# Attention rounds of a two-layer transformer kernel: the order of the next pair's projections and weight transposes

## The chip, the cores and the metric

One core of a Trainium2 chip runs the whole program. The time is device microseconds of one execution. The kernel before takes 734.81 us (median of 3 runs, 733.37 to 735.15).

## The reference

Two layers on 1024 tokens of width 256. The part that matters here is the first layer: causal attention with 16 heads of width 128, beside it a feed-forward network (FFN) with ternary weights.

```python
x = L0_attn_x
xn = _layernorm(x, axis=-1)
x = x + _L0_attn_ref(xn, W_K, W_Q, W_V, W_O) + _L0_ffn_ref(xn, w_fc, w_proj)
...
def _L0_attn_ref(x, W_K, W_Q, W_V, W_O):
    k = jnp.einsum('ihd,bpd->biph', W_K, x)
    q = jnp.einsum('ihd,bpd->biph', W_Q, x)
    v = jnp.einsum('ihd,bpd->biph', W_V, x)
    scores = jnp.einsum('biph,biqh->biqp', k, q)
    mask = jnp.tril(jnp.ones((pos, pos), dtype=x.dtype))
    masked = scores * mask - 1e10 * (1.0 - mask)
    attn = jax.nn.softmax(masked / jnp.sqrt(d_head), axis=-1)
    z = jnp.einsum('biqp,biph->biqh', attn, v)
    z_flat = jnp.transpose(z, (0, 2, 1, 3)).reshape(b, pos, -1)
    return jnp.einsum('df,bqf->bqd', W_O, z_flat)
...
def _L0_ffn_ref(x, w_fc, w_proj):
    h = bitlinear(x, w_fc)
    h = jax.nn.gelu(h, approximate=False)
    return bitlinear(h, w_proj)
```

`bitlinear` normalises a row, quantises it by its maximum and multiplies it with ternary weights. The second layer (a decay attention and a mixture of experts) comes after the part that the change touches.

## The kernel before

**Rounds.** The 16 heads are worked off as 8 pairs, one attention round each. Seven rounds are one loop (`Round` ROUND), the last one is written out by its own lists (LAST), since it does work for the second layer in place of preparing a next pair. Each round also takes one of the 8 tiles of 128 tokens through the FFN. Every value is held as a high and a low part: ScalarE copies a PSUM bank to the high part in SBUF, VectorE subtracts that from the bank and gets the low part. A product is three matmuls (high by high, low by high, high by low; `three`, L1432 to L1435).

**Steps.** A round has 16 softmax steps, 8 row tiles for each of the two heads, the longest row tile first (so steps 7 and 15 have the shortest and step 8 the longest). In step s TensorE does the scores of s, the transposes of the probabilities of step s-3, and then what BESIDE lists for s. ScalarE in step s copies out what TensorE finished beside step s-1 (`finished`, `high`), then the high part of the transposed probabilities of s-3, then the exponential of s; in step 7 the exponential goes first (EXP_FIRST). VectorE in step s does the row maximum of s, the reciprocal of the row sums of s-1, the low parts of what was finished beside s-1 (`low`), and the low part of the transposed probabilities of s-3; in steps 6 and 9 these low parts go ahead of the row maximum (LOWS_FIRST). POOL divides the probabilities by their sums. TensorE does the scores of step s into one of two buffers `sc`, the probability transposes into the two banks `tp`, and everything beside the steps into the two banks `gp`, which are banks 0 and 1 of the lists; after the last step (the tail, AFTER) the banks `tp` serve too, as banks 2 and 3.

**Names.** Q and K with pair member and column half (K01: keys of the first head of the pair, second 512 tokens), V0 to V3 the values of a quarter of the tokens, AV with member and half the products of probabilities and values, O0 to O3 the output projection, Wq, Wk, Wv, Wo the four 128x128 transposes of a weight's raw tile, each copied to `wT_q` and so on. FT turns the quantised FFN row tile `xq_tile` (two transposes, into `fxT`), F0 and F1 are the first FFN product with the GELU, `ffn` steps 0 to 3 on VectorE normalise and quantise that row `h`, H0 and H1 turn it, FP is the second product. Q10, K10, K11, Q11 belong to the pair of the round; Wq, Wk, Wv and, in the tail, K01, Q00, K00, Q01 already to the next one.

**Banks.** TILE_BANKS and BANKS give each name its bank. Before TensorE writes one, `free` makes it wait for the last reader of the name that had the bank before:

```python
before = r.order.before[name]
if before in r.order.read_by_dve:
    pe.wait_ge(g_lo, r.read(before))
elif before:
    pe.wait_ge(g_hi, r.acted(before))
```

`g_lo` counts VectorE's low parts in the order of the names. AV01 is done in three parts in steps 8 to 10 and holds its bank all the time; only its first part waits for the bank. SP loads ahead: `prefetch` waits for Wo, FT, Wq and Wv in that order, and issues a load behind each of them.

Of the kernel before, what the change touches and what calls it, by code (L numbers as in the profile page):

```python
# [74 lines left out]
def transformer_kernel(nc, x, w_k, w_q, w_v, w_o, w_fc, w_proj, qkv_w, qkv_norm_w, proj_w, proj_norm_w, norm_w, decay,  # L75
# [12 lines left out]
    H1, D1 = decay.shape[0], D // decay.shape[0]  # L88
# [6 lines left out]
    with ctx:  # L95
# [35 lines left out]
        for a in range(2):  # L131
            if a:
# [198 lines left out]
        DVE_READS = ("XT", "W", "Q", "K", "V", "AV", "FT", "H", "GM", "GN", "GT", "T4", "T5", "T6", "T7", "O", "FP", "E")  # L331
        START = Order(XT + ["Wq", "Wk", "Q00", "Q01", "Wv", "GM", "K00", "K01"] + T8 + ["GN"], ACT_READS, DVE_READS, 2)

        BESIDE = {0: ["V0"], 1: ["Q10"], 2: ["K10"], 3: ["V1"], 4: ["K11"], 5: ["Q11"], 6: ["V2", "Wo"],
# [3 lines left out]

        WITH_TILES = ["V0", "Q10", "K10", "V1", "K11", "Q11", "V2", "Wo", "V3", "AV01", "FT", "AV00", "Wq", "Wk",
                      "Wv", "AV11"]  # L340
        TILE_BANKS = [0, 1, 0, 1, 0, 1, 0, 1, 1, 0, 0, 1, 0, 1, 0, 1]

        LOWS_FIRST = (6, 9)


        EXP_FIRST = (7,)
        SUMS_LAST = (3, 6)
        AFTER = ["F0", "F1", "K01", "Q00", "K00", "Q01", "O2", "AV10", "O3", "O0", "H0", "H1", "O1", "FP"]

        FFN_STEPS = {"Q00": 1, "O2": 2, "AV10": 3}  # L350

        LAST_BESIDE = {**BESIDE, 13: ["E0"], 14: ["F0", "F1"], 15: ["E1", ("AV11", 0, 2)], 16: ["E2", ("AV11", 2, 4)],
                       17: ["E3"], 18: ["E4", "E5", ("AV11", 4, 6), ("AV11", 6, 8)]}
        LAST_TILES = ["V0", "Q10", "K10", "V1", "K11", "Q11", "V2", "Wo", "V3", "AV01", "FT", "AV00", "E0", "F0", "F1", "E1",
                      "E2", "E3", "E4", "E5", "AV11"]
        LAST_TILE_BANKS = [0, 1, 0, 1, 0, 1, 0, 1, 1, 0, 0, 1, 4, 0, 5, 4, 6, 7, 4, 0, 1]
        AFTER_LAST = ["AV10", "O2", "O3", "TQ0", "TQ1", "H0", "H1", "O0", "O1", "TQ2", "TP", "GT", "FP"]
        BANKS_LAST = [5, 2, 3, 6, 7, 0, 4, 1, 5, 2, 3, 4, 6]
        NAMES = WITH_TILES + AFTER
        BANKS = TILE_BANKS + [0, 2, 3, 1, 0, 2, 3, 1, 0, 2, 3, 1, 0, 2]  # L360
        ROUND = Order(NAMES, ACT_READS, DVE_READS, BANKS)
        LAST = Order(LAST_TILES + AFTER_LAST, ACT_READS, DVE_READS, LAST_TILE_BANKS + BANKS_LAST)
        banks4 = [gp[0], gp[1], tp[0], tp[1]]
# [74 lines left out]
        def finished(s, r):  # L438

            table = LAST_BESIDE if r.order is LAST else BESIDE  # L440
            names = [x_ if isinstance(x_, str) else x_[0] for x_ in table.get(s, ())
# [60 lines left out]
        def _(sp):  # L502
# [45 lines left out]
            def prefetch(u, r, more):  # L548
                for name in WITH_TILES:

                    load = {"FT": load_xq, "Wo": load_q, "Wq": load_o}.get(name)
                    if load or (name == "Wv" and more):
                        sp.wait_ge(g_ready, r.ready(name))
                    if load:
                        load(u + 1)
                    elif name == "Wv" and more:
                        load_kv(u + 2)
                store_tern1(u)
                load_raw1(u + 1)
# [267 lines left out]
        def _(act):  # L827
            def high(names, r):

                for name in names:  # L830
                    act.wait_ge(g_ready, r.ready(name))
                    if name in ("F0", "F1"):
                        c = int(name[1])

                        nc.scalar.activation(chunk(h, c), r.bank(name)[:], ACT.Gelu, scale=ngamma[:, 0:1]).then_inc(g_hi, 1)
                        continue
                    dst = place(name)[0]
                    if name == "GT":
                        act.wait_ge(gate_zero, 1)
                    if name[0] == "U" or name[:2] in ("TQ", "TP"):  # L840
                        nc.scalar.activation(dst, r.bank(name)[:].bitcast(BF16)[:, 0:CH].rearrange("p (a b) -> p a b", a=2),
                                             ACT.Copy).then_inc(g_hi, 1)
                        continue
                    nc.scalar.activation(dst, as_shape(r.bank(name), dst), ACT.Copy,  # L844
                                         scale=SCALE if name[0] == "Q" else 1.0).then_inc(g_hi, 1)
# [19 lines left out]
            def heads(u, r):  # L865
                for s in range(2 * NT):
                    if s in EXP_FIRST:
                        exp(u, s)
                    if s >= 1 and (r is not last_round or s < 2 * NT - 1):
                        high(finished(s - 1, r), r)  # L870
                    if s >= LAG:
                        high_p(u, s - LAG)
                    if s not in EXP_FIRST:
                        exp(u, s)
                if r is last_round:
                    high(finished(2 * NT - 2, r), r)
                high(finished(2 * NT - 1, r), r)
                for s in range(2 * NT - LAG, 2 * NT):
                    high_p(u, s)
                    high(finished(s + LAG, r), r)  # L880
# [37 lines left out]
            with act.Fori(0, PAIRS - 1) as u:  # L918
                r = attention_round(u)
                heads(u, r)  # L920
                high([x_ for x_ in AFTER if x_ in ROUND.read_by_act], r)
            u, r = PAIRS - 1, last_round
# [80 lines left out]
        def _(dve):  # L1003
# [174 lines left out]
            def ffn(u, r, k):  # L1178

                def did(ins, k):  # L1180
                    ins.then_inc(ffn_step, 1)

                def after(k):
                    dve.wait_ge(ffn_step, FSTEPS * u + k)

                if k == 0:
                    dve.wait_ge(g_hi, r.acted("F1"))
                    for c in range(2):
                        did(nc.vector.bn_stats(hstats[:, c, :], chunk(h, c)), 1 + c)
                    after(2)  # L1190

                    dve.sem_inc(dve_waits, 1)
                    did(nc.vector.bn_aggr(hmv[:], hstats[:].rearrange("p a b -> p (a b)")), 3)
                    after(3)
                    did(nc.vector.tensor_scalar(hrow[:, 0:1], hmv[:, 1:2], EPS_BIT, None, ALU.add), 4)
                elif k == 1:
                    dve.wait_ge(ffn_pow, u + 1)
                    did(nc.vector.tensor_scalar(h[:], h[:], hmv[:, 0:1], hrow[:, 0:1], ALU.subtract, ALU.mult), 5)
                elif k == 2:
                    after(5)  # L1200
                    did(nc.vector.tensor_reduce(hrow[:, 1:2], h[:], AX.X, ALU.max, apply_absolute_value=True), 6)
                    after(6)
                    did(nc.vector.reciprocal(hrow[:, 2:3], hrow[:, 1:2]), 7)
                    after(7)
                    did(nc.vector.tensor_scalar(hrow[:, 3:4], hrow[:, 2:3], QB, None, ALU.mult), 8)
                    did(nc.vector.tensor_scalar(hrow[:, 4:5], hrow[:, 1:2], 1.0 / QB, None, ALU.mult), 9)
                elif k == 3:
                    after(9)
                    did(nc.vector.tensor_scalar(h[:], h[:], hrow[:, 3:4], QB, ALU.mult, ALU.min), 10)
                    after(10)  # L1210
                    did(nc.vector.tensor_scalar(h[:], h[:], -QB, hrow[:, 4:5], ALU.max, ALU.mult), 11)
# [10 lines left out]
            with dve.Fori(0, PAIRS - 1) as u:  # L1222
                r = attention_round(u)
                heads(u, r)
                ffn(u, r, 0)
                for name in [x_ for x_ in AFTER if x_ in ROUND.read_by_dve]:
                    if name == "FP":
# [183 lines left out]
        def _(pe):  # L1411
# [36 lines left out]
            def project(name, r):  # L1448
                a, c = int(name[1]), int(name[2])
                g = free(r, name)  # L1450
                w = wT[name[0].lower()]
                if name[1:] == "00":

                    pe.wait_ge(g_lo, r.read("W" + name[0].lower()))
                for k in range(KT):
                    last = three(g[:], [v[:, k, a * P:(a + 1) * P] for v in w],
                                 [v[:, k, c * CH:(c + 1) * CH] for v in xnT], k == 0, k == KT - 1)
                last.then_inc(g_ready, 1)
# [108 lines left out]
            def beside(u, r, s):  # L1567
                for x_ in (LAST_BESIDE if r is last_round else BESIDE).get(s, ()):
                    if not isinstance(x_, str):
# [54 lines left out]
            def after_heads(u, r):  # L1624
                for name in AFTER_LAST if r is last_round else AFTER:
                    if name[0] in "QK":
# [227 lines left out]
```

## Time and profile before

| what | us |
|---|---|
| median of 3 runs | 734.81 |
| profiled execution | 734.97 |
| its span | 733.2 |
| TensorE matmuls busy | 686.2 (94%) |
| VectorE busy | 519.5 (71%) |
| ScalarE busy | 379.0 (52%) |
| POOL busy | 196.8 (27%) |
| mean granted TensorE clock | 0.978 of full |

The span runs from the first to the last instruction; some 1.8 us lie around it. Of the span some 39 us are preparation, then come eight attention rounds, and the second layer takes the rest from about 580 us on. A clock of 1.00 is 2.4 GHz, 0.50 is 1.2 GHz. In the rows, PE is TensorE, DVE is VectorE, ACT is ScalarE. A matmul's end is modelled, and the next one starts before it: the pace of TensorE is read from start to start. A tile's name comes without its number, so gp stands for both of its banks; `raw_q` also holds the raw output weights.

### The profile page before, as it was taken

To read this page: it belongs to the slowest core of one execution; us is meant where nothing else is said; L and a number is where in the kernel's file an instruction comes from. 1 tells how busy PE (TensorE), PEld (TensorE's weight loads), DVE (VectorE), ACT (ScalarE), POOL (GpSimd) and SP (SyncE) were. 2 spreads that over 40 slices of the span, in tenths; PEclk is the share of its full clock that TensorE was granted. 3 is DMA by queue.
4 is the path that set the end of the run, shared out by engine and by line. 5 is a ranking of instruction groups with operands and counts; after the bars stand their busy time and mean duration, and the time that the engine had idled before them with its cause. 6 is when DMAs were issued, how large, how long until landed. Compare 5 with 4: busy or idle time off the path is not lost.

```text
span 733.2 us, 13872 instructions
## 1 busy us (share of the span) xinstructions
PE 686.2 (94%) x4418; PEld 603.9 (82%) x4418; DVE 519.5 (71%) x1164; ACT 379.0 (52%) x832; POOL 196.8 (27%) x305
## 2 busy tenths in 40 slices
PE   3699999999999999999999999999999795899997
PEld 2478888878888888888788888888887774899997
DVE  5776778667876777776677767776767983775774
ACT  3546646563764466455637654664558571322322
POOL 2324202310430133023103411330233382411313
PEclk9779999999999999999999999999999998899999
DMA  8400200010001001000200010010033019854230
GB/s 286 158 1 16 62 1 0 14 61 0 14 19 42 0 14 60 1 0 14 61 0 3 18 54 0 14 32 0 1 80 91 12 46 213 216 89 63 51 51 22
DMA packets 40253, 34.49 MB, mean 47 GB/s; under 512 B 4994, under 2 KB 39074, under 8 KB 39970
## 3 DMA queue, kind: packets, MB, share of 16 engines
q1 hardware_dynamic: 40226, 34.15, 18.2%
q8 instruction: 15, 0.25, 0.2%
q14 instruction: 12, 0.10, 0.0%
HBM read 24.18 MB, written 9.96 MB: 47 GB/s over the span
## 4 chain that ended last, share of the span: by engine, by line
PE 82%; DVE 9%; ACT 3%; issue 2%; DMA 2%; SPq 1%; POOL 1%; DVEq 0%; ACTq 0%
PE gp L1433 11%; PE gp L1435 11%; PE gp L1434 11%; PE tp L1439 9%; PE sc L1488 6%; PE sc L1483 5%; PE sc L1484 5%; PE sc L1772 4%; PE gp L1439 3%; PE tp L1433 3%; PE tp L1435 2%; PE tp L1434 2%; PE tp L1557 2%; DMA qk_scratch<-stagh 1%; PE sc L1486 1%
## 5 line engine op out<-in xcount | busy, mean ns | idle before, releaser
L691 POOL TENSOR_SCALAR prob<-prob,rinv 128x1024 f32<-128x1024 f32 (+7 forms) x128 | 95.9, 751 | 208.2 <-DVE rinv L1130 208.2
L852 ACT ACTIVATE prob<-sc,nmax 128x1024 f32<-128x1024 f32 (+7 forms) x128 | 95.4, 745 | 86.6 <-DVE nmax L1125 86.6
L1125 DVE TENSOR_REDUCE nmax<-sc 128x1 f32<-128x1024 f32 (+7 forms) x128 | 96.5, 754 | 54.9 <-PE sc L1488 53.8
L1439 PE MATMUL tp<-ident,prob 128*128 128x128 f32 x576 | 83.4, 274 | 4.2 <-DVE pT1l L1138 3.5
L1439 PEld LDWEIGHTS tp<-ident,prob 128*128 128x128 f32 x576 | 67.9, 141 | 12.7 <-DVE pT1l L1138 5.4
L861 ACT ACTIVATE pT1h<-tp 128x512 fp32r<-128x512 f32 (+3 forms) x128 | 59.4, 517 | 26.6 <-PE tp L1439 26.6
L1138 DVE TENSOR_TENSOR pT1l<-tp,pT1h 128x512 fp32r<-128x512 f32 (+3 forms) x128 | 69.1, 581 | 2.9 <-ACT pT1h L861 2.5
L1433 PE MATMUL gp<-pT1h,vh 128*128 128x512 f32 (+2 forms) x128 | 50.0, 391 | 0.7
L861 ACT ACTIVATE pT0h<-tp 128x512 fp32r<-128x512 f32 (+1 forms) x64 | 27.4, 439 | 41.2 <-PE tp L1439 40.9
L1434 PE MATMUL gp<-pT1l,vh 128*128 128x512 f32 (+2 forms) x128 | 46.0, 360 | 0.0
L1435 PE MATMUL gp<-pT1h,vl 128*128 128x512 f32 (+2 forms) x128 | 45.9, 359 | 0.0
L1138 DVE TENSOR_TENSOR pT0l<-tp,pT0h 128x512 fp32r<-128x512 f32 (+1 forms) x64 | 30.2, 480 | 15.4 <-ACT pT0h L861 15.4
L1433 PE MATMUL gp<-wT_vh,xnTh 128*128 128x256 f32 x128 | 37.9, 296 | 0.0
L1435 PE MATMUL gp<-wT_vh,xnTl 128*128 128x256 f32 x128 | 36.6, 286 | 0.0
L1434 PE MATMUL gp<-wT_vl,xnTh 128*128 128x256 f32 x128 | 36.6, 286 | 0.0
L712 POOL TENSOR_TENSOR xrow<-xrow,half 128x1 f32<-128x1 f32 x8 | 4.5, 559 | 118.3 <-DVE xrow L1104 118.3
L1483 PE MATMUL sc<-kT1h,qT1h 128*128 128x512 f32 (+4 forms) x96 | 34.7, 362 | 0.0
L1071 DVE TENSOR_TENSOR vl<-gp,vh 128x512 fp32r<-128x512 f32 x32 | 21.8, 681 | 17.5 <-ACT vh L844 17.5
L1483 PE MATMUL sc<-kT0h,qT0h 128*128 128x512 f32 (+4 forms) x96 | 34.1, 356 | 0.0
L1488 PE MATMUL sc<-kT0h,qT0l 128*128 128x512 f32 (+4 forms) x96 | 33.5, 403 | 0.0
L1484 PE MATMUL sc<-kT0l,qT0h 128*128 128x512 f32 (+4 forms) x96 | 33.1, 347 | 0.0
L1488 PE MATMUL sc<-kT1h,qT1l 128*128 128x512 f32 (+4 forms) x96 | 32.9, 397 | 0.0
(500 smaller groups left out, 2063.3 us busy)
## 6 DMA issues: line engine op xcount, KB each, us to landing
qk_scratch<-stagh SPq DMA_DIRECT2D x16, 256.0 KB, 3.3
st_q<-qk_scratch SPq DMA_DIRECT2D x16, 192.0 KB, 5.0
st_k<-qk_scratch SPq DMA_DIRECT2D x16, 192.0 KB, 5.2
raw_q<-in_L_attn_W_Q_dram SPq DMA_DIRECT2D x8, 256.0 KB, 2.8
raw_k<-in_L_attn_W_K_dram SPq DMA_DIRECT2D x8, 256.0 KB, 2.7
raw_v<-in_L_attn_W_V_dram SPq DMA_DIRECT2D x8, 256.0 KB, 3.0
raw_q<-in_L_attn_W_O_dram SPq DMA_DIRECT2D x8, 256.0 KB, 2.6
qk_scratch<-stagl SPq DMA_DIRECT2D x8, 256.0 KB, 3.2
```

The lines of the kernel that those rows point to most:

```text
L691: nc.gpsimd.tensor_scalar(prob[s % 4][:, 0:w], prob[s % 4][:, 0:w], rinv[:, s % 4:s % 4 + 1], 1.0, ALU.mult, ALU.mult).then_inc(pn_done, 1)
L852: nc.scalar.activation(prob_view(prob[s % 4], TILE[s]), score_view(sc[s % 2], TILE[s]), ACT.Exp, bias=nmax[:, s % 4:s % 4 + 1], accum_out= ...
L861: nc.scalar.activation(pT[i // 4][0][:, 4 * b:4 * b + w, q:q + P], tp[(TG[s] + b) % 2][:, 0:w * P].rearrange("p (j q) -> p j q", q=P), ACT ...
L1125: nc.vector.tensor_reduce(nmax[:, s % 4:s % 4 + 1], score_view(sc[s % 2], i), AX.X if i < 4 else AX.XY, ALU.max, negate=True).then_inc(max ...
L1138: nc.vector.tensor_tensor(pT[i // 4][1][:, 4 * b:4 * b + w, q:q + P], tp[(TG[s] + b) % 2][:, 0:w * P].rearrange("p (j q) -> p j q", q=P), ...
L1433: mm(out, lhs[0], rhs[0], start=start, stop=False, **kw)
L1434: mm(out, lhs[0], rhs[1], start=False, stop=False, **kw)
L1435: return mm(out, lhs[1], rhs[0], start=False, stop=stop, **kw)
L1439: last = nc.tensor.transpose(g[:, k * P:(k + 1) * P], b, idn)
L1483: mm(sc[s % 2][:, b, 0:wd], ql[0], kT[a][0][:, k0:k0 + wd], start=True, stop=False)
L1484: mm(sc[s % 2][:, b, 0:wd], ql[0], kT[a][1][:, k0:k0 + wd], start=False, stop=False)
L1488: last = mm(sc[s % 2][:, b, 0:wd], ql[1], kT[a][0][:, k0:k0 + wd], start=False, stop=True)
```

## The change

In the looped rounds the key weights of the next pair (Wk) and the FFN row tile (FT) are turned beside step 7, which had nothing beside it, instead of steps 14 and 12. Query weights (Wq) go from step 13 to step 14. The next pair's K01, so far in the tail, is done beside step 13. The bank lists follow: Wk takes bank 0 after V2, FT bank 1 after Wo, V3 bank 1 after FT, AV01 bank 0 after Wk, AV00 bank 1 after V3, K01 bank 0, Wq bank 1, Wv bank 0, AV11 bank 1; the tail's banks move up by one name. In the last round FT moves to step 7 as well; there is no Wk or K01 there. A projection of keys or queries for the first head now waits for its weights' low part in both halves, not just in the first.

```diff
         BESIDE = {0: ["V0"], 1: ["Q10"], 2: ["K10"], 3: ["V1"], 4: ["K11"], 5: ["Q11"], 6: ["V2", "Wo"],
+                  7: ["Wk", "FT"],
                   8: [("AV01", 0, 2), "V3", ("AV01", 2, 4)], 9: [("AV01", 4, 6)], 10: [("AV01", 6, 8)],
-                  11: [("AV00", 0, 2)], 12: ["FT", ("AV00", 2, 4)], 13: ["Wq"], 14: ["Wk"],
+                  11: [("AV00", 0, 2)], 12: [("AV00", 2, 4)], 13: ["K01"], 14: ["Wq"],
                   15: ["Wv", ("AV11", 0, 2)], 16: [("AV11", 2, 4)], 18: [("AV11", 4, 6), ("AV11", 6, 8)]}
-        WITH_TILES = ["V0", "Q10", "K10", "V1", "K11", "Q11", "V2", "Wo", "V3", "AV01", "FT", "AV00", "Wq", "Wk",
+        WITH_TILES = ["V0", "Q10", "K10", "V1", "K11", "Q11", "V2", "Wo", "Wk", "FT", "V3", "AV01", "AV00", "K01", "Wq",
                       "Wv", "AV11"]
-        TILE_BANKS = [0, 1, 0, 1, 0, 1, 0, 1, 1, 0, 0, 1, 0, 1, 0, 1]
+        TILE_BANKS = [0, 1, 0, 1, 0, 1, 0, 1, 0, 1, 1, 0, 1, 0, 1, 0, 1]
...
-        AFTER = ["F0", "F1", "K01", "Q00", "K00", "Q01", "O2", "AV10", "O3", "O0", "H0", "H1", "O1", "FP"]
+        AFTER = ["F0", "F1", "Q00", "K00", "Q01", "O2", "AV10", "O3", "O0", "H0", "H1", "O1", "FP"]
...
-        LAST_TILES = ["V0", "Q10", "K10", "V1", "K11", "Q11", "V2", "Wo", "V3", "AV01", "FT", "AV00", "E0", "F0", "F1", "E1",
+        LAST_TILES = ["V0", "Q10", "K10", "V1", "K11", "Q11", "V2", "Wo", "FT", "V3", "AV01", "AV00", "E0", "F0", "F1", "E1",
                       "E2", "E3", "E4", "E5", "AV11"]
-        LAST_TILE_BANKS = [0, 1, 0, 1, 0, 1, 0, 1, 1, 0, 0, 1, 4, 0, 5, 4, 6, 7, 4, 0, 1]
+        LAST_TILE_BANKS = [0, 1, 0, 1, 0, 1, 0, 1, 1, 1, 0, 1, 4, 0, 5, 4, 6, 7, 4, 0, 1]
...
-        BANKS = TILE_BANKS + [0, 2, 3, 1, 0, 2, 3, 1, 0, 2, 3, 1, 0, 2]
+        BANKS = TILE_BANKS + [0, 2, 3, 1, 0, 2, 3, 1, 0, 2, 3, 1, 0]
...
-                if name[1:] == "00":
+                if a == 0:

                     pe.wait_ge(g_lo, r.read("W" + name[0].lower()))
```

## Rows read from the trace of the kernel before

**Rows 1.** Windows, pair 3's round: each engine's busy us (instructions), clock, DMA

```profile
245.54:313.40 67.86, 66.77 (x429) 58.00 (x427) 49.20 (x105) 38.94 (x83) 15.79 (x22) 1.00 0.06 20
```

**Rows 2.** Timeline, steps 7 and 8, TensorE: start, length, engine, line, out<-in, [idle before]

```profile
265.93 0.37 PE L1488 MATMUL sc<-kT0h,qT0l 128*128 128x256 f32 x1
...
266.49 0.48 PE L1483 MATMUL sc<-kT1h,qT1h 128*128 128x512 f32 x1
...
267.55 0.71 PE L1488 MATMUL sc<-kT1h,qT1l 128*128 128x512 f32 x2
...
268.47 0.47 PE L1433 MATMUL gp<-pT1h,vh 128*128 128x512 f32 x1
```

**Rows 3.** Timeline, the same steps, ScalarE and VectorE

```profile
267.02 0.59 ACT L844 ACTIVATE vh<-gp 128x512 fp32r<-128x512 f32 x1
...
267.64 0.69 DVE L1071 TENSOR_TENSOR vl<-gp,vh 128x512 fp32r<-128x512 f32 x1 [0.95 <-ACT vh L844]
...
268.25 0.68 DVE L1071 TENSOR_TENSOR wT_ol<-gp,wT_oh 128x512 fp32r<-128x512 f32 x1
...
269.44 1.21 DVE L1125 TENSOR_REDUCE nmax<-sc 128x1 f32<-128x1024 f32 x1
...
270.64 0.54 DVE L1138 TENSOR_TENSOR pT0l<-tp,pT0h 128x384 fp32r<-128x384 f32 x1
```

**Rows 4.** Timeline, steps 13 to 15, TensorE

```profile
285.14 0.65 PE L1439 MATMUL gp<-ident,raw_q 128*128 128x128 f32 x4 [0.47 <-DVE fxTl L1071]
...
286.86 0.60 PE L1439 MATMUL gp<-ident,raw_k 128*128 128x128 f32 x4
287.21 0.36 PE L1483 MATMUL sc<-kT1h,qT1h 128*128 128x256 f32 x1
...
288.33 0.66 PE L1439 MATMUL tp<-ident,prob 128*128 128x128 f32 x4 [0.39 <-DVE pT1l L1138]
...
289.52 0.49 PE L1433 MATMUL gp<-pT1h,vh 128*128 128x512 f32 x1
```

**Rows 5.** Timeline, steps 13 to 15, VectorE

```profile
284.60 0.41 DVE L1071 TENSOR_TENSOR fxTl<-gp,fxTh 128x256 fp32r<-128x256 f32 x1
...
288.69 0.69 DVE L1071 TENSOR_TENSOR wT_kl<-gp,wT_kh 128x512 fp32r<-128x512 f32 x1
```

**Rows 6.** Timeline, the tail: TensorE, POOL and VectorE

```profile
296.85 0.39 PE L1433 MATMUL tp<-xnTh,wT_kh 128*128 128x512 f32 x1
...
298.24 0.39 PE L1433 MATMUL gp<-xnTh,wT_qh 128*128 128x512 f32 x1
...
300.32 0.57 POOL L731 TENSOR_TENSOR hrow<-hrow,half 128x1 f32<-128x1 f32 x1 [9.34 <-DVE hrow L1195]
...
301.39 0.80 DVE L1198 TENSOR_SCALAR h<-h,hmv,hrow 128x1024 f32<-128x1024 f32 x1
...
304.55 1.21 DVE L1201 TENSOR_REDUCE hrow<-h 128x1 f32<-128x1024 f32 x1
...
307.91 0.75 DVE L1211 TENSOR_SCALAR h<-h,hrow 128x1024 f32<-128x1024 f32 x1
...
308.79 0.60 PE L1439 MATMUL tp<-ident,h 128*128 128x128 f32 x4
```

**Rows 7.** Timeline, TensorE in the preparation and in the second layer

```profile
24.79 0.79 PE L1433 MATMUL gp<-xnTh,wT_kh 128*128 128x512 f32 x1 [0.21 <-DVE wT_vl L1071]
...
27.94 0.47 PE L1434 MATMUL gp<-xnTl,wT_kh 128*128 128x512 f32 x1
...
586.12 1.07 PE L1439 MATMUL gp<-ident,x 128*128 128x128 f32 x8 [3.04 <-DVE x L1268]
...
615.09 1.10 PE L1742 MATMUL sc<-st_q,st_k 128*128 128x256 f32 x4 [1.93 <-DMA st_k<-qk_scratch]
```

**Rows 8.** Windows of 1 us after the two waits; the clock is the third last column

```profile
586.00:587.00 1.00, 0.88 (x8) 0.86 (x8) 0.40 (x3) 0.21 (x1) 0.89 (x2) 1.00 0.00 0
...
616.00:617.00 1.00, 1.00 (x5) 1.00 (x5) 0.00 (x0) 0.00 (x0) 0.00 (x0) 0.50 1.25 171
```

More of the change, by code:

```diff
@@ L332, in transformer_kernel @@
         START = Order(XT + ["Wq", "Wk", "Q00", "Q01", "Wv", "GM", "K00", "K01"] + T8 + ["GN"], ACT_READS, DVE_READS, 2)
-        BESIDE = {0: ["V0"], 1: ["Q10"], 2: ["K10"], 3: ["V1"], 4: ["K11"], 5: ["Q11"], 6: ["V2", "Wo"],
+        BESIDE = {0: ["V0"], 1: ["Q10"], 2: ["K10"], 3: ["V1"], 4: ["K11"], 5: ["Q11"], 6: ["V2", "Wo"], 7: ["Wk", "FT"],
                   8: [("AV01", 0, 2), "V3", ("AV01", 2, 4)], 9: [("AV01", 4, 6)], 10: [("AV01", 6, 8)],
[1 row of a table removed]
[1 row of a table added]
                   15: ["Wv", ("AV11", 0, 2)], 16: [("AV11", 2, 4)], 18: [("AV11", 4, 6), ("AV11", 6, 8)]}
-        WITH_TILES = ["V0", "Q10", "K10", "V1", "K11", "Q11", "V2", "Wo", "V3", "AV01", "FT", "AV00", "Wq", "Wk",
+        WITH_TILES = ["V0", "Q10", "K10", "V1", "K11", "Q11", "V2", "Wo", "Wk", "FT", "V3", "AV01", "AV00", "K01", "Wq",
                       "Wv", "AV11"]
-        TILE_BANKS = [0, 1, 0, 1, 0, 1, 0, 1, 1, 0, 0, 1, 0, 1, 0, 1]
+        TILE_BANKS = [0, 1, 0, 1, 0, 1, 0, 1, 0, 1, 1, 0, 1, 0, 1, 0, 1]
         LOWS_FIRST = (6, 9)
```

## The prediction

> **What bounds the kernel now.** I read the page's engine shares first, where TensorE is by far the busiest. A busy share can hide pauses, so I looked at one round next: of the 67.86 us of pair 3 TensorE is busy for 66.77, at full clock [rows 1]; the six rounds from pair 1 on are as long to 0.05 us. An attention round is a stream of TensorE instructions almost without gaps, and whatever makes TensorE wait is paid in full. Then I followed that round in order of time, TensorE beside VectorE and ScalarE. The reader should look for the places where TensorE takes over a bank, or a tile, just as its last user is done: AV01 at 268.47 in step 8 [rows 2], Wq at 285.14, the transposes at 288.33 and AV11 at 289.52 in steps 13 to 15 [rows 4], H0 at 308.79 in the tail [rows 6]. The change touches all of them.
>
> **Steps 7 and 8: Wk and FT, the term that decides.** Step 7 had nothing beside its scores. Before, TensorE ends the transposes of step 4's probabilities and goes on to the scores of step 8 at 266.49 [rows 2]. After, Wk stands there, and by the bank list it takes bank 0, whose last user is V2. When is V2 read out? That chain begins at the scores of step 7, whose last matmul ends at 265.93 + 0.37 = 266.30 [rows 2]: row maximum on VectorE, exponential on ScalarE (which does it ahead of the copies in step 7), V2's high copy from 267.02, its low part on VectorE from 267.64 to 268.33 [rows 3]. From an end on VectorE to the waiting TensorE instruction it takes 0.13 us (FT's low part ends at 284.60 + 0.41 = 285.01 [rows 5], Wq starts at 285.14 [rows 4]). So Wk starts at 268.46 instead of 266.49: **1.97 us idle**. Its four transposes take 0.35 (286.86 to 287.21 [rows 4]), up to 268.81. FT takes bank 1, whose last user Wo is read out at 268.25 + 0.68 = 268.93 [rows 3], so FT starts at 269.06, another 0.25 idle. Its two transposes take half of Wk's, 0.17. The scores of step 8 start at 269.23, 2.74 late.
>
> TensorE runs in order: all of step 8 is queued behind these waits, and so is VectorE's row maximum of step 8. The scores and the three transposes behind them take 268.47 - 266.49 = 1.98 [rows 2], so AV01 could start at 271.21. But AV01 writes bank 0 too and now waits for Wk's low part, which VectorE's order puts behind the row maximum and the reciprocal of step 8. The scores' last matmul ends 267.55 + 0.71 - 266.49 = 1.77 after their first starts [rows 2], at 271.00. VectorE starts its next low part 270.64 - 269.44 = 1.20 after it starts the row maximum [rows 3], and Wk's takes 0.69 as V2's does: 272.20 to 272.89. AV01 starts at 273.02, **1.81 us idle**. Against 268.47 that is +4.55, of which 0.52 is work that leaves other steps. V3 takes bank 1 after FT, whose low part of 0.41 ends near 273.3, ahead of V3 at 274.5: no price. What could shorten the chain is ScalarE, but its copy of Wk can start at 269.1 and is done 2.5 us before VectorE asks. I give the term 0.2 us either way.
>
> **Steps 12 to 15.** FT (0.17) leaves step 12, Wk (0.35) leaves step 14, Wq goes from 13 to 14, K01 comes to 13. K01 is six matmuls, 296.85 to 298.24 = 1.39 [rows 6]. It waits for nothing: AV01 left bank 0 in step 10, its weights are there since 272.9. Before, TensorE pauses for FT's low part (0.47), for a low part of the probabilities (0.39) [rows 4] and before AV11, where Wk's low part ends at 288.69 + 0.69 [rows 5] and AV11 starts 0.14 later, though at 0.35 for each four transposes from 288.33 it could have started near 289.05. That makes some 1.3 us. After, VectorE has the same list in steps 14 and 15, with K01's low part in the place of Wq's and Wq's in that of Wk's, each on 512 columns; and its inputs are no earlier, since K01's 1.39 fills the pauses. So Wq's low part comes out where Wk's did, near 288.7, and AV11 starts at 289.5 again. VectorE sets the end of this stretch, which therefore stays **as long as before** though it holds 1.39 - 0.52 = 0.87 more work. Bounds: +0.9 if no pause shrinks, and 0.87 - 1.3 = -0.4 if all do. I take 0.
>
> **The tail.** K01 leaves it: -1.39 as long as nothing else is late. Next in line is the FFN's row: VectorE ends it at 307.91 + 0.75 = 308.66, and H0 starts at 308.79 [rows 6], with no slack at all. But the row moves too. POOL's power ends at 300.32 + 0.57 = 300.89; the row is normalised only at 301.39 [rows 6], because the low parts of K01 and Q00 go first, and one of them leaves: 301.02. Then normalising (0.80), two low parts and an output read (0.61 each, as from 267.64 to 268.25 [rows 3]) lead to the maximum at 303.65 instead of 304.55; their inputs come 1.39 earlier. From there to the row's end it was 4.11, or less where it holds a wait: done by 307.76, H0 by 307.89, against a TensorE that is free at 307.40. So 0 to 0.5 is lost; I take 0.2, **-1.2** for the tail, bounds -1.39 and 0 (the row doesn't move). In the new bank order V0 still waits for the last read of the round before, and step 0's scores for the same read as now: the seam of the rounds is free.
>
> **Queues.** SP waits for Wo, FT, Wq, Wv in that order in both kernels. FT's row is loaded some 13 us earlier, Wo's raw weights some 2 us later and most of a round ahead of their use. VectorE ends the quantised row in step 3, ahead of FT in step 7. POOL's list is untouched. All of it costs nothing.
>
> **The last pair** has no Wk or K01 here: FT alone waits for Wo, 2.74 - 0.17 = +2.6; its AV01 takes V2's bank and doesn't wait.
>
> **Sum.** Per looped round +4.55 + 0 - 1.2 = +3.35; by the bounds 4.35 - 0.4 - 1.39 = +2.6 to 4.75 + 0.9 = +5.7. Seven rounds +23.5, with the last +26.1. The profiled execution took 734.97 (span 733.2, 1.8 around it): **761.1** at full clock. The median of the runs, 734.81, is 0.16 lower.
>
> **The clock.** The rounds run at 2.4 GHz. Elsewhere in this trace the granted clock fell to 0.50, the level of 1.2 GHz, about long waits: after 1.93 us of waiting at 615.09 [rows 7] it was 0.50 from 616 on [rows 8]. After 3.04 us at 586.12 [rows 7] it still stood at 1.00 [rows 8]. At the lower level 512-column matmuls start every 0.45 us (seven from 24.79 to 27.94 [rows 7]) instead of 0.23 (six in 1.39 [rows 6]), so a fall that lasts for such seven matmuls costs 7 x 0.22 = 1.5 us. There are 15 new waits of 1.8 to 2.2 us; none or all of them with a fall gives 0 to 23 us. The rows speak for both, so I take a fall at half of the eight first, longer waits: +6.0. The forecast is 761.1 + 6.0 - 0.2 = **766.9**. The Trainium skill, "TensorE: Matmul & The Clock Gate", section "Why this matters for your kernels", only asks that idle gaps of more than about 3 us be avoided. By it none of these waits would lower the clock, and the sum would end at 761. The row of 1.93 us speaks against that.
>
> **Rivals.** (a) The clock holds throughout: 761. For it the 586.12 row, against it 615.09. This is where the skill's rule would end. (b) It falls at every wait: 761.1 + 15 x 1.5 = 784; for and against it the same two rows, and 15 of 15 is much. (c) Only the first wait is real, because Wk's low part gets in before AV01 asks: 761 - 7 x 1.81 = 748. Against it: VectorE's order is written out. (d) **Faster**: the low parts of V2, Wo and Wk are over before TensorE asks. It decides at V2's end by 266.36 instead of 268.33. Then the tail's gain is left: 734.8 - 7 x 1.2 = 726. Against it: the chain begins at scores that TensorE itself ends at 266.30. The Trainium skill, "Perfetto Trace Analysis", section "Optimization Strategy", reads a gap that repeats on the engine that should be saturated as a sign that the next tile may find no room; the trace of before has no such gap in step 7, and no run here shows it yet.
>
> **Chances and range.** Forecast 0.54, a 0.27, b 0.10, c 0.04, d 0.03, some balance within the noise 0.02. About 0.3% is what measuring this kernel can tell from no change: faster 0.03, same 0.02, slower 0.95. The range begins where case a has its lower bounds, 735 + 7 x 2.6 + 2.4 = 756, less 1 for the durations that I carried over, and reaches most of the way to b: 755 to 782.
>
> **What would show it.** Right: in every looped round TensorE idle by some 2 us before the transposes of raw_k, released by vl; 0.25 before xq_tile by wT_ol; 1.8 before AV01's first matmul by wT_kl; the waits on fxTl gone; K01 between the transposes of step 10 and the scores of step 14; rounds of 71 us, and slices at 0.50 behind step 7 in some. Wrong: no wait on vl in step 7 (then d), pauses of steps 13 to 15 gone (the sum is then too high by up to 2 us), a longer wait of H0 for h (the tail then gives less).

## The result and the profile after

The changed kernel takes **764.62 us** (median of 4 runs, 762.73 to 765.28) against 734.51 for the kernel before beside it: a ratio of 1.041 [1.0385, 1.043], slower. The forecast was 766.9, its range 755 to 782. The profiled execution took 764.49, its span is 762.7.

The list of TensorE's waits, of the kernel after: who was waited for, us in total, times, longest.

```profile
PE gp L1439 <- DVE vl L1071: 12.1, 7, 1.7
PE gp L1433 <- DVE wT_kl L1071: 10.5, 7, 1.6
...
PE tp L1439 <- DVE pT1l L1138: 3.1, 8, 0.4
...
PE gp L1439 <- DVE wT_ol L1071: 2.2, 1, 2.2
```

Before, no wait of the looped rounds but those of 0.47 for fxTl and 0.39 for pT1l reached 0.3 us by its bracket [rows 4]. Now the two largest entries are seven waits each, one per looped round: Wk's bank for V2's low part, AV01's bank for Wk's low part. The wait for fxTl is gone, the one for pT1l is still there, and the last pair has one for wT_ol.

Pair 4 (counted from 0) and pair 5, windows over a whole round: length, busy us of PE, PEld, DVE, ACT and POOL (instructions), clock, DMA.

```profile
328.30:399.25 70.95, 66.93 (x428) 58.02 (x427) 49.19 (x105) 39.19 (x83) 15.77 (x22) 1.00 0.06 19
399.25:471.52 72.27, 68.52 (x429) 58.98 (x427) 49.20 (x105) 39.20 (x83) 15.77 (x22) 0.98 0.06 19
```

Against [rows 1] a round at full clock has the same TensorE work and 3.1 us more of standing still. Pair 5 has the same waits and 1.3 us more, at a mean clock of 0.98: there the clock fell. TensorE in steps 7 and 8 of pair 4, the timeline (columns as in [rows 2]):

```profile
348.88 0.60 PE L1439 MATMUL tp<-ident,prob 128*128 128x128 f32 x4
351.21 0.65 PE L1439 MATMUL gp<-ident,raw_k 128*128 128x128 f32 x4 [1.73 <-DVE vl L1071]
351.81 0.43 PE L1439 MATMUL gp<-ident,xq_tile 128*128 128x128 f32 x2
352.00 0.48 PE L1483 MATMUL sc<-kT1h,qT1h 128*128 128x512 f32 x1
...
353.60 0.49 PE L1439 MATMUL tp<-ident,prob 128*128 128x128 f32 x3
355.74 0.49 PE L1433 MATMUL gp<-pT1h,vh 128*128 128x512 f32 x1 [1.65 <-DVE wT_kl L1071]
```

In the kernel before the same four transposes are followed by the scores of step 8 after 0.36 (266.49 [rows 2]):

```profile
266.13 0.60 PE L1439 MATMUL tp<-ident,prob 128*128 128x128 f32 x4
```

By that pace the transposes from 348.88 would be done at 349.24; Wk starts 1.97 later. The brackets say a little less, since they count from a modelled end. VectorE in the same steps shows what it was doing meanwhile:

```profile
350.39 0.69 DVE L1071 TENSOR_TENSOR vl<-gp,vh 128x512 fp32r<-128x512 f32 x1 [0.94 <-ACT vh L844]
351.00 0.68 DVE L1071 TENSOR_TENSOR wT_ol<-gp,wT_oh 128x512 fp32r<-128x512 f32 x1
...
353.80 1.23 DVE L1125 TENSOR_REDUCE nmax<-sc 128x1 f32<-128x1024 f32 x1 [1.52 <-PE sc L1488]
...
355.01 0.67 DVE L1071 TENSOR_TENSOR wT_kl<-gp,wT_kh 128x512 fp32r<-128x512 f32 x1
```

V2's low part waits for ScalarE's copy, which stands behind the exponential of step 7; Wk's low part stands behind a row maximum whose scores TensorE itself could only start after the first wait. VectorE is idle for 1.52 us just ahead of that row maximum.

Steps 13 to 15 of pair 4 on TensorE, with K01 in them, answer to [rows 4]:

```profile
369.48 0.37 PE L1433 MATMUL gp<-pT0h,vh 128*128 128x256 f32 x1
...
371.51 0.47 PE L1433 MATMUL gp<-xnTh,wT_kh 128*128 128x512 f32 x1
...
374.00 0.60 PE L1439 MATMUL gp<-ident,raw_q 128*128 128x128 f32 x4
...
375.47 0.66 PE L1439 MATMUL tp<-ident,prob 128*128 128x128 f32 x4 [0.39 <-DVE pT1l L1138]
375.96 0.60 PE L1439 MATMUL gp<-ident,raw_v 128*128 128x128 f32 x4
376.66 0.50 PE L1433 MATMUL gp<-pT1h,vh 128*128 128x512 f32 x1
```

VectorE there, and the same row maximum in the kernel before:

```profile
373.66 0.42 DVE L1125 TENSOR_REDUCE nmax<-sc 128x1 f32<-128x256 f32 x1 [0.38 <-PE sc L1488]
...
375.84 0.69 DVE L1071 TENSOR_TENSOR wT_ql<-gp,wT_qh 128x512 fp32r<-128x512 f32 x1
```

```profile
286.45 0.41 DVE L1125 TENSOR_REDUCE nmax<-sc 128x1 f32<-128x256 f32 x1
```

AV11 still starts 0.13 behind a low part, now Wq's (376.66 for 375.84 + 0.69). But VectorE has waited 0.38 for scores that stand behind K01 on TensorE; before, it had no such wait.

The tail's row on VectorE and H0 on TensorE, against 307.91 and 308.79 [rows 6]:

```profile
393.71 0.75 DVE L1211 TENSOR_SCALAR h<-h,hrow 128x1024 f32<-128x1024 f32 x1
```

```profile
394.61 1.04 PE L1439 MATMUL tp<-ident,h 128*128 128x128 f32 x8
```

Counted from AV11's start, the row ends at 17.80 (before 19.14), H0 starts at 17.95 (before 19.27): row and reader moved together.

**The clock.** Windows of 1 us about the first wait of pair 4 and of pair 5:

```profile
351.00:352.00 1.00, 0.79 (x6) 0.61 (x7) 1.00 (x3) 0.43 (x2) 1.00 (x2) 1.00 0.01 2
352.00:353.00 1.00, 1.00 (x6) 0.65 (x5) 0.28 (x1) 0.78 (x2) 0.92 (x2) 1.00 0.00 0
...
422.00:423.00 1.00, 0.83 (x7) 0.66 (x7) 1.00 (x3) 0.43 (x2) 1.00 (x2) 1.00 0.00 0
423.00:424.00 1.00, 1.00 (x5) 0.82 (x4) 0.23 (x1) 0.73 (x2) 0.92 (x2) 0.52 0.00 0
424.00:425.00 1.00, 1.00 (x5) 0.48 (x4) 0.00 (x0) 0.00 (x0) 0.02 (x1) 0.50 0.43 102
425.00:426.00 1.00, 1.00 (x4) 0.70 (x4) 0.00 (x0) 0.00 (x0) 0.00 (x0) 0.50 0.12 29
426.00:427.00 1.00, 0.62 (x4) 0.27 (x2) 0.93 (x1) 0.34 (x1) 0.00 (x0) 0.78 0.00 0
```

The wait is the same in both, 1.73 by its bracket. In pair 5 the clock drops to 0.50 (1.2 GHz) about a microsecond after TensorE has taken up work again, and is back at 1.00 by 427. That happens in pairs 1, 2, 3, 5 and in the last, behind the first wait each time.

### The profile page after: what moved, and what is told of

Same layout as the page of the kernel before. It is cut to its first block, busy times and chain, and to the rows that moved or that the text cites. A ratio compares the mean times of both kernels' runs of the same rounds, so it can differ in the third digit from the quotient of the medians.

```text
span 762.7 us, 13888 instructions
## 1 busy us (share of the span) xinstructions
PE 692.6 (91%) x4418; PEld 606.6 (80%) x4418; DVE 519.6 (68%) x1164; ACT 381.2 (50%) x832; POOL 196.9 (26%) x305
## 4 chain that ended last, share of the span: by engine, by line
PE 79%; DVE 11%; issue 3%; ACT 3%; DMA 2%; SPq 1%; POOL 1%; DVEq 0%; ACTq 0%
PE gp L1433 11%; PE gp L1435 11%; PE gp L1434 11%; PE tp L1439 8%; PE sc L1488 6%; PE sc L1484 5%; PE sc L1483 5%; PE sc L1772 4%; PE gp L1439 3%; PE tp L1433 2%; PE tp L1435 2%; PE tp L1434 2%; PE gp L1557 2%; DMA qk_scratch<-stagh 1%; PE sc L1486 1%
## 5 line engine op out<-in xcount | busy, mean ns | idle before, releaser
L1439 PEld LDWEIGHTS tp<-ident,prob 128*128 128x128 f32 x576 | 69.5, 143 | 11.9 <-DVE pT1l L1138 4.1
L1433 PEld LDWEIGHTS gp<-pT1h,vh 128*128 128x128 f32 x128 | 24.2, 189 | 17.4 <-DVE wT_kl L1071 12.6
L1488 PE MATMUL sc<-kT1h,qT1l 128*128 128x512 f32 (+4 forms) x96 | 35.5, 426 | 0.0
L1484 PE MATMUL sc<-kT1l,qT1h 128*128 128x512 f32 (+4 forms) x96 | 34.8, 364 | 0.0
```

The costliest lines, as they stand in the source:

```text
L1433: mm(out, lhs[0], rhs[0], start=start, stop=False, **kw)
L1439: last = nc.tensor.transpose(g[:, k * P:(k + 1) * P], b, idn)
L1484: mm(sc[s % 2][:, b, 0:wd], ql[0], kT[a][1][:, k0:k0 + wd], start=False, stop=False)
L1488: last = mm(sc[s % 2][:, b, 0:wd], ql[1], kT[a][0][:, k0:k0 + wd], start=False, stop=True)
```

## The experiments

Since each round repeats to 0.1 us, all runs can be read by one table: a looped round at full clock, cut by TensorE's start times at step 8's scores, AV01, AV00's second part (its first 256-column matmul) and AV11.

| kernel | to step 8 | to AV01 | to AV00 | to AV11 | tail | round |
|---|---|---|---|---|---|---|
| before | 20.94 | 1.98 | 13.92 | 7.11 | 23.90 | 67.85 |
| after | 23.70 | 3.74 | 13.74 | 7.18 | 22.59 | 70.95 |
| e1 copies first | 22.11 | 1.84 | 13.72 | 7.18 | 22.52 | 67.37 |
| e2 Wk's low part first | 23.70 | 1.83 | 13.72 | 7.18 | 22.57 | 69.00 |
| e3 Wk in step 9 | 20.90 | 1.98 | 14.38 | 7.84 | 22.54 | 67.64 |
| e4 K01 in the tail | 23.67 | 3.74 | 13.72 | 6.45 | 23.88 | 71.46 |
| e5 wait filled | 23.71 | 3.74 | 13.72 | 7.18 | 22.58 | 70.93 |
| e6 exponential behind | 22.65 | 3.74 | 13.73 | 7.18 | 22.53 | 69.83 |
| e7 before, with orders | 20.94 | 1.85 | 13.92 | 7.11 | 23.88 | 67.70 |
| e8 FT in step 11 | 20.94 | 1.99 | 14.39 | 7.17 | 22.53 | 67.02 |
| e9 e1, K01 in the tail | 22.12 | 1.85 | 13.70 | 6.45 | 23.89 | 68.00 |
| e10 e8 with orders | 20.95 | 1.85 | 14.39 | 7.18 | 22.56 | 66.93 |

**e1, copies first.** My theory was that the loss is the read-out of two banks; the rival, that the moved work itself or the bank lists cost it. The changed kernel with other orders on ScalarE and VectorE in steps 7 and 8:

```diff
-        LOWS_FIRST = (6, 9)
+        LOWS_FIRST = (6, 7, 8, 9)
-        EXP_FIRST = (7,)
+        EXP_FIRST = ()
```

> The changed kernel, with another order on ScalarE and VectorE alone: in step 7 ScalarE copies V2 and Wo before the exponential, and in steps 7 and 8 VectorE takes the low parts before the row maximum. TensorE's program is untouched. Bank theory (the loss is three waits for low parts): V2's low part is over at 266.7 of the old time scale instead of 268.3, Wk waits 0.35 instead of 1.97 us, AV01 does not wait; AV01 starts 1.1 us later than in the kernel before instead of 4.5, the clock does not fall in the rounds, 731 to 737 us. Rival (the six transposes ahead of step 8's scores make its softmax chain late, whatever the banks do): no gain, 758 to 765 us.

Measured: 732.08 us, 0.9967 [0.9954, 0.998]. Steps 7 and 8 of the same pair, TensorE:

```profile
332.10 0.60 PE L1439 MATMUL tp<-ident,prob 128*128 128x128 f32 x4
332.83 0.65 PE L1439 MATMUL gp<-ident,raw_k 128*128 128x128 f32 x4
333.43 0.43 PE L1439 MATMUL gp<-ident,xq_tile 128*128 128x128 f32 x2
333.62 0.48 PE L1483 MATMUL sc<-kT1h,qT1h 128*128 128x512 f32 x1
...
335.21 0.49 PE L1439 MATMUL tp<-ident,prob 128*128 128x128 f32 x3
335.46 0.48 PE L1433 MATMUL gp<-pT1h,vh 128*128 128x512 f32 x1
```

Of the first wait 0.37 is left (332.83 for 332.46), of the second nothing. The whole loss, and a little more, hangs on when two banks are read out. The work, its place and the banks are those of the changed kernel.

**e2, Wk's low part first**, one half of that: `LOWS_FIRST = (6, 8, 9)`, nothing else.

> The changed kernel, with VectorE's low parts of Wk and FT ahead of the row maximum in step 8 and nothing else. Bank theory: the wait of Wk for V2 stays at 1.7 us by the profile, the wait of AV01 for Wk's low part goes (7 x 1.8 = 12.7 us), the clock still falls in some rounds: 751 to 755 us. Rival (one stall that only moves: what TensorE does not wait for in step 8 it waits for later in the round): 760 to 765 us.

Measured: 748.84 us, 1.0206 [1.0185, 1.0227], below both. The second wait is gone (1.83 for 3.74 in the table), so rival c of the prediction falls: in the changed kernel it is real. It was worth 1.95 a round with the order that takes it away, of which e7 shows 0.13 to be the order's own. The time is lower than expected because the clock fell in two looped rounds and the last pair, not in four and the last.

**e3, Wk beside step 9.** FT and Wk leave step 7 altogether; K01 stays beside step 13.

```diff
-                  8: [("AV01", 0, 2), "V3", ("AV01", 2, 4)], 9: [("AV01", 4, 6)], 10: [("AV01", 6, 8)],
-                  11: [("AV00", 0, 2)], 12: ["FT", ("AV00", 2, 4)], 13: ["Wq"], 14: ["Wk"],
+                  8: [("AV01", 0, 2), "V3", ("AV01", 2, 4)], 9: ["Wk", ("AV01", 4, 6)], 10: [("AV01", 6, 8)],
+                  11: [("AV00", 0, 2)], 12: ["FT", ("AV00", 2, 4)], 13: ["K01"], 14: ["Wq"],
...
+        TILE_BANKS = [0, 1, 0, 1, 0, 1, 0, 1, 1, 1, 0, 0, 1, 0, 1, 0, 1]
...
```

> The kernel before, with K01 beside step 13 as in the change, but Wk beside step 9 on bank 1, which V3 has left by then, and FT in step 12 as before; Wq in step 14. Step 7 stays empty. Bank theory: no wait in steps 7 to 10; 0.35 more work in step 9, the stretch to AV11 some 0.6 us longer as FT's wait stays, the tail 1.3 shorter: 0.35 us less per round, 731 to 734 us against 734.5. Rival (K01 is not hidden in steps 13 to 15 but lengthens them by its 1.4 us): 734 to 737 us.

Measured: 733.72 us, 0.9987 [0.9976, 0.9998]. Steps 7 and 8 are as before to 0.04 us, and what the rest of the change gains is small. The list of TensorE's waits shows where it stays: FT's low part is late again, now for K01.

```profile
PE gp L1433 <- DVE fxTl L1071: 2.7, 7, 0.4
```

**e4, K01 in the tail.** The changed kernel with Wk and FT in step 7, but K01 back in the tail and Wq in step 13.

> The changed kernel with K01 back in the tail, Wq beside step 13 and nothing beside step 14. Theory (VectorE's list sets the end of steps 13 to 15, so K01 cost nearly nothing there): the stretch to AV11 gets only some 0.5 us shorter, the tail 1.3 longer: 768 to 771 us. Rival (with FT and Wk gone the pauses of that stretch would have closed by themselves, so that moving K01 brought next to nothing): the stretch 1.3 us or more shorter, 762 to 766 us.

Measured: 763.91 us, 1.04 [1.0376, 1.0424]. The time is the rival's, but not its reason. At full clock the round is 71.46 against 70.95: K01's move does gain. What hid it is the clock, which in the profiled executions fell in two rounds here (pair 0 and the last) and in five of the changed kernel. This run alone would have misled; e9 repeats it without falls.

**e5, the wait filled.** This prices the clock.

```diff
+                if s == 7:
+                    pe.wait_ge(exp_done, 2 * NT * u + s)
+                    for _ in range(7):
+                        mm(sc[0][:, 0, :], qT[0][0][:, 0:P], kT[0][0][:, 0:CH], start=True, stop=True)
```

> The changed kernel with seven extra 512-column matmuls of TensorE at the end of step 7, ahead of Wk, into the score buffer that step 8 overwrites; they add nothing to the outputs and fill the first wait (some 1.6 of 1.97 us), so that the time to the next useful matmul stays as it was. Theory (the clock falls because TensorE stands idle in the first wait): no slice at 0.50 behind step 7, every looped round 70.9 to 71.0 us as the changed kernel's two rounds without a fall, so the four falls of 0.92 to 1.37 us in the loop (4.7 together) and the one in the last pair (about 1) go: 758 to 760. Rival (the falls have nothing to do with the wait, or the filler itself lengthens the path): rounds of 71.9 to 72.3 remain, 763 to 767.

Measured: 757.62 us, 1.0308 [1.0291, 1.0326], 7.0 us less than the changed kernel for more work, and just below the 758 that I gave. TensorE in pair 4, and windows over the rounds of pairs 4 and 5:

```profile
345.08 0.60 PE L1439 MATMUL tp<-ident,prob 128*128 128x128 f32 x4
345.44 1.87 PE L1571 MATMUL sc<-kT0h,qT0h 128*128 128x512 f32 x7
347.41 0.65 PE L1439 MATMUL gp<-ident,raw_k 128*128 128x128 f32 x4
```

```profile
324.50:395.40 70.90, 68.53 (x435) 59.20 (x434) 49.21 (x105) 39.19 (x83) 15.78 (x22) 1.00 0.06 19
395.40:466.33 70.93, 68.54 (x435) 59.22 (x434) 49.20 (x105) 39.19 (x83) 15.78 (x22) 1.00 0.06 19
```

Wk starts 1.97 after the transposes' end as it did (347.41 for 345.44), but no window behind step 7 is below 1.00 in any round. From pair 1's start to pair 7's it takes 425.56 us, 430.32 in the changed kernel: four falls, 1.2 each. The last pair adds 1.3. The second wait, 1.65 by its bracket and left as it was, lets the clock fall in no round.

**e6, ScalarE's order alone**: `EXP_FIRST = ()`, nothing else.

> The changed kernel with only ScalarE's order of step 7 undone (the exponential behind the copies); VectorE's order is as in the changed kernel. Theory: the first wait is made of two orders in a row; ScalarE's costs about 1.0 us of it, VectorE's row maximum ahead of the low part the rest. So the first wait falls from 1.97 to some 1.0 us per round, the second (1.8 to 2.0) stays: rounds of 69.9 to 70.1 at full clock, 752 to 758 in all. Rival: VectorE's row maximum alone decides when V2's low part starts, ScalarE's order brings nothing: first wait 1.9 or more, 761 to 766.

Measured: 749.75 us, 1.0206 [1.019, 1.0223]. VectorE and TensorE in pair 4:

```profile
340.95 0.29 DVE L1125 TENSOR_REDUCE nmax<-sc 128x1 f32<-128x128 f32 x1 [0.86 <-PE sc L1488]
341.15 0.15 DVE L1130 RECIPROCAL rinv<-rsum 128x1 f32<-128x1 f32 x1
341.23 0.67 DVE L1071 TENSOR_TENSOR vl<-gp,vh 128x512 fp32r<-128x512 f32 x1
```

```profile
342.03 0.65 PE L1439 MATMUL gp<-ident,raw_k 128*128 128x128 f32 x4 [0.68 <-DVE vl L1071]
```

vl has no wait for vh any more. The first stretch shrinks by 1.05, with VectorE's order (e1) by another 0.54: ScalarE's order is the larger part of the wait. With the shorter wait the clock falls in no round, so the time is below the 752 that I gave as the lower end.

**e7, the orders on the kernel before**: e1's two lines there, and nothing else.

> The kernel before with both orders of the copies-first run (exponential of step 7 behind the copies, low parts of steps 7 and 8 ahead of the row maximum) and nothing else. Theory: with nothing beside step 7 nobody waits for these copies, so the orders bring nothing by themselves and the 2.8 us that the copies-first run gained over the kernel before are K01's (0.5 us a round): 734 to 736 here, rounds of 67.8 to 67.9. Rival: the gain was that of the orders, and the move of the change brings nothing: 731 to 733.

Measured: 733.75 us, 0.9985 [0.9974, 0.9996], rounds of 67.70. Between the two: the orders by themselves give 0.15 a round (in step 8, 1.85 for 1.98), the other 0.33 of e1 are the change's.

**e8, FT in step 11**, on e3:

```diff
-                  11: [("AV00", 0, 2)], 12: ["FT", ("AV00", 2, 4)], 13: ["K01"], 14: ["Wq"],
+                  11: [("AV00", 0, 2), "FT"], 12: [("AV00", 2, 4)], 13: ["K01"], 14: ["Wq"],
```

> The kernel before with K01 beside step 13, Wk beside step 9 in bank 1, Wq beside step 14, as in the run with Wk at step 9, and FT behind the first part of AV00 in step 11 in place of ahead of the second part in step 12. Theory: FT's low part is then read out a step before K01 needs the bank, the wait of 0.39 us at step 13 goes and nothing takes its place: rounds of 67.3 us for 67.7, 730 to 732. Rival: FT now waits for AV01's low part in bank 0, which stands behind the row maximum of step 11, and the 0.39 us come back there: 733 to 735.

Measured: 729.1 us, 0.9928 [0.9911, 0.9944], below the 730 that I gave: the wait in e3, 0.39 by its bracket, was 0.63 by TensorE's starts, so the stretch to AV11 shrinks by 0.67. In pair 4 FT takes its bank at once, and K01 finds its own read out: no wait is listed at either.

```profile
344.10 0.38 PE L1439 MATMUL gp<-ident,xq_tile 128*128 128x128 f32 x2
...
347.86 0.48 PE L1433 MATMUL gp<-xnTh,wT_kh 128*128 128x512 f32 x1
```

**e9, K01's worth without the clock**: e1 with K01 back in the tail.

> The copies-first run (732.1 us, no fall of the clock in its looped rounds) with K01 back in the tail and Wq back in step 13, so that the worth of K01's move is read without the clock. Theory: in the tail K01 costs 1.3 us, beside step 13 it costs 0.7, so the move is worth 0.55 us a round: rounds of 67.9 to 68.0 us for 67.4, 735 to 737 in all. Rival 1 (the forecast's reading: the stretch of steps 12 to 15 is as long with or without K01): 1.2 us a round, 740 to 741. Rival 2 (its move is worth nothing, as the time of the earlier run with K01 in the tail suggested): 731 to 733.

Measured: 735.72 us, 1.0009 [0.9997, 1.0021], 3.6 more than e1. Steps 14 and 15 there, TensorE:

```profile
354.16 0.77 PE L1439 MATMUL tp<-ident,prob 128*128 128x128 f32 x5 [0.34 <-DVE pT1l L1138]
...
356.23 0.66 PE L1439 MATMUL tp<-ident,prob 128*128 128x128 f32 x4 [0.83 <-DVE pT1l L1138]
```

Without K01 the stretch to AV11 is 6.45, with it 7.18: K01's six matmuls, with Wq a step later to make room, cost 0.73 there, half of 1.39. K01 fills most of the two waits of 0.34 and 0.83, of which one of 0.39 is left. Against that Wq's low part, now on VectorE just ahead of AV11, holds AV11 back by 0.35 in the changed kernel: Wv's transposes from 375.96 would be done at 376.31, AV11 starts at 376.66. K01 also puts one more low part on VectorE's list, so this run alone does not tell the two engines apart. In the tail K01 costs 1.37 (23.89 - 22.52). The move is worth 0.6 a round.

**e10, e8 with e1's orders.**

> The run with FT in step 11 (729.1 us) with the orders of the copies-first run on top (exponential of step 7 behind the copies, low parts of steps 7 and 8 ahead of the row maximum). Theory: the orders gave the kernel before 0.15 us a round by themselves, in steps that FT's place doesn't touch, so they add up: rounds of 66.9, 727.5 to 728.5. Rival: TensorE has no gap left there for them to close: 729 to 730.

Measured: 728.36 us, 0.9916 [0.9896, 0.9936], rounds of 66.93. The round shrinks by 0.09 and the medians by 0.7; the intervals of e8 and e10 overlap, so the orders are a likely small gain on top and no more. Both beat the kernel before and the changed one.

## Why the prediction came out as it did

**Steps 7 and 8: right.** Forecast +2.74 to the scores, +1.81 to AV01; measured 23.70 - 20.94 = +2.76 and 3.74 - 1.98 = +1.76. The chain (exponential, vh, vl, then TensorE; scores, row maximum, wT_kl, then AV01) is the one that was read from the rows of before. e1 shows that it is the cause and e6 splits its first half. The rows that I named for it are there, but for the short wait before xq_tile: Wk to FT is 0.60 instead of 0.35, and no bracket shows it.

**Steps 12 to 15: the number near, the reason half right.** I held that VectorE sets the end of this stretch, with the same list in steps 14 and 15 and inputs no earlier, so that it stays as long though it holds 0.87 more work. It did stay: with the part ahead of it, -0.18 and +0.07 for a forecast of 0, and AV11 does start on VectorE's last low part. But VectorE no longer sets where that list begins: it waits 0.38 there for scores behind K01. So the 0 is two moves that cancel, and that they do so to 0.1 us did not follow from my reasoning: by e9 the work that leaves shortens the stretch to AV11 by 0.66, and K01 with Wq a step later lengthens it by 0.73. K01 is half free, not free.

**The tail: -1.31 for -1.2.** I took 0.2 for H0's wait; there is none, because the FFN row came forward by 1.34, nearly as far as TensorE, and not by 0.9. I had kept the 4.11 from the row's maximum to its end, though I saw that it might hold a wait. It held one of 0.32, for a copy of ScalarE, which went: from 390.61 to 394.46 it is 3.85. The maximum itself came forward by 1.08, for 0.90 in my sum.

**Sum.** Per looped round at full clock +3.1 for +3.35, the difference being the small terms of the tail and of steps 8 to 15. e5 is the changed kernel without falls: 757.6 where I had 760.9. Of that, 7 rounds at 0.25 are 1.8 and the last pair 0.3 (71.48 in e5, 69.19 before: +2.3 for +2.6); the rest, some 1.2, is gained before pair 1, which starts 1.86 later than in the kernel before (111.70 for 109.84) and not 3.1. Up to there, and again in the second layer, the clock stands at 0.50 for stretches that differ between executions (up to 45 us in the profile before, up to 42 in that of e5).

**The clock: near in size by luck.** I took four falls of 1.5 us, 6.0. There were five, at 0.9 to 1.4 in the rounds and 1.3 in the last pair, 6.1 by the rounds and 7.0 by e5's medians. That a fall comes at about half of the first waits was a choice between two rows that I took to contradict each other [rows 7, 8]. They do not: I stopped reading the trace of before too early. Behind the wait of 3.04 us at 586.12 the clock fell as well:

```profile
587.00:588.00 1.00, 0.19 (x2) 0.00 (x0) 0.97 (x5) 0.87 (x2) 1.00 (x1) 0.94 0.00 0
588.00:589.00 1.00, 0.76 (x4) 0.79 (x5) 1.00 (x2) 0.00 (x0) 0.75 (x5) 0.50 0.00 0
```

A second wait, of 1.05 us and ending at 588.24, lies there too, so these rows don't show which of the two the fall belongs to; but they are no support for rival a. That the fall comes behind the first wait and not the second was in the forecast, and e5 bears it out. The forecast as a whole is 2.3 us off because two errors partly cancel: 3.3 too much in the sum, 1.0 too little for the clock. What decides whether a given wait tips the clock is still open: e2 has the same wait in seven rounds and falls in two, e4 in one.

The Trainium skill, "TensorE: Matmul & The Clock Gate", section "Why this matters for your kernels", asks that idle gaps of more than about 3 us be avoided. By it e5 and the changed kernel would have been equal; they are 7.0 us apart, and the clock fell behind waits of 1.97 us. Here the measurement decides: rival a, where the rule led, was 3.6 us too low. The Trainium skill, "Perfetto Trace Analysis", section "Optimization Strategy", reads a gap that repeats on the engine that should be saturated as a possible lack of room for the next tile. The seven waits of 1.73 are such gaps, and what TensorE waits for in them is a bank; but e1 shrank them from 1.97 by TensorE's starts to 0.37 without a further bank, by reading the old ones out sooner.

## What to carry to other kernels

A slot with nothing in it on the bounding engine is not free: before work is put there, look up when the bank that it will write is read out, on every engine of the chain and in the order in which these engines take their work. When the place is wanted, two orders on the readers or another step whose bank is long free turn a loss of 4% into a gain, of 0.3% (e1) and 0.7% (e8). Compare variants by the length of a round at full clock, since falls of TensorE's clock of 1 us each come and go between kernels and can hide a gain, as in e4.

## What was not expected of the hardware

Seven matmuls that compute nothing made the kernel 7.0 us faster (e5), because TensorE had no wait of 2 us behind which its clock could fall. The clock stays at 1.00 during the wait and falls after it has ended: in pair 5 Wk starts at 422.17 at full clock, and only from 423 on do the slices stand at 0.52 and 0.50. Waits with the same length to 0.01 us led to a fall in four of seven looped rounds of the changed kernel, in two of e2's and in one of e4's; those of 1.65 and less in the rounds (the second wait in e5, both in e6) led to none. The wait of 2.25 in the last pair led to a fall in all three.
